# A state-space mixer with a mixture of experts: the gating product of a channel tile, and the transposes of the finished result, each set one step later

**Profiler page.** The page is one execution under the profiler, slowest core; times in us unless marked ns, Lnnn a source line. Parts: engine busy times, 40 slices in busy tenths (PEclk is TensorE's granted clock), DMA queues, the critical chain, the costliest instruction groups (busy, mean ns, idle before and its releaser), DMA issues.

```text
span 1338.7 us, 21783 instructions
## 1 busy us (share of the span) xinstructions
PE 1136.0 (85%) x7363; PEld 720.7 (54%) x7363; DVE 1039.4 (78%) x1614; ACT 724.5 (54%) x1204; POOL 796.8 (60%) x447
## 2 busy tenths in 40 slices
PE   6777767866786666788999799999999999999995
PEld 2222222322332222376777587787777778777773
DVE  3889899989898899846678346677677878887873
ACT  5545645564556343443221136666667777776772
POOL 1888887888778968512255336565555546545543
PEclk8889899889888889889999899999999999999997
DMA  3600410152015202233435338899899999999993
GB/s 131 238 18 19 180 79 30 62 186 83 34 40 182 97 28 88 69 122 48 65 54 172 47 64 249 256 257 252 248 257 289 305 292 299 300 296 296 289 283 47
DMA packets 56567, 212.60 MB, mean 159 GB/s; under 512 B 7728, under 2 KB 7856, under 8 KB 45504
## 3 DMA queue, kind: packets, MB, share of 16 engines
q1 hardware_dynamic: 33920, 160.53, 34.1%
q0 software_dynamic: 22304, 49.82, 19.1%
q10 hardware_dynamic: 288, 1.57, 0.3%
HBM read 173.62 MB, written 38.27 MB: 158 GB/s over the span
## 4 chain that ended last, share of the span: by engine, by line
PE 45%; DVE 24%; DMA 10%; issue 10%; POOL 7%; ACT 4%; DVEq 0%; ACTq 0%; POOLq 0%
PE pu L1082 23%; PE py L1097 11%; DVE dA L1247 8%; DMA out<-yb,meta 8%; DVE hc L1257 4%; PE yp L1026 4%; DVE hp L1247 3%; POOL dBu L593 3%; PE tp L1106 2%; POOL out L670 2%; DMA xg<-rows_dram,tok_of 2%; DVE stat L1168 1%; DVE in_tile L1524 1%; PE yp L1009 1%; PE pp L952 1%
## 5 line engine op out<-in xcount | busy, mean ns | idle before, releaser
L1082 PE MATMUL pu<-xT,up_hl 128*128 128x256 f16 (+3 forms) x4608 | 457.2, 261 | 21.8 <-ACT xT L878 10.7
L1082 PEld LDWEIGHTS pu<-xT,up_hl 128*128 128x128 f16 (+1 forms) x4608 | 416.2, 107 | 74.2 <-issue 35.8
L670 POOL DMA_INDIRECT out<-yb,meta x111 | 232.8, 2097 | 369.9 <-DVE yb L1347 223.8
L593 POOL TENSOR_TENSOR dBu<-ring,Bb 128x1024 f32<-128x1024 f32 x128 | 301.0, 2354 | 91.0 <-DVE hp L1247 72.3
L1026 PE MATMUL yp<-hc,ident 128*128 128x512 f32 x384 | 234.0, 701 | 136.8 <-DVE hc L1257 136.6
L1247 DVE TENSOR_TENSOR_SCAN dA<-dA,dBu 128x512 f32<-128x512 f32 x192 | 229.4, 1216 | 32.4 <-POOL dBu L593 23.8
L786 ACT ACTIVATE dA<-ring,negA 128x512 f32<-128x512 f32 x256 | 168.7, 684 | 134.3 <-DVE hc L1257 134.1
L1097 PE MATMUL py<-dn_hl,a_hl 128*128 128x512 f16 (+1 forms) x999 | 226.2, 379 | 0.0
L1026 PEld LDWEIGHTS yp<-hc,ident 128*128 128x128 f32 x384 | 70.8, 217 | 279.6 <-DVE hc L1257 249.8
L1317 DVE SCALAR_TENSOR_TENSOR up_hl<-up_raw,up_hl 128x704 f16<-128x704 f32 x200 | 176.7, 884 | 14.4 <-ACT up_hl L852 14.1
L852 ACT ACTIVATE up_hl<-up_raw 128x704 f16<-128x704 f32 x200 | 155.1, 778 | 8.8 <-DVE yv L1215 8.8
(11 more groups left out here) (185 smaller groups left out, 987.8 us busy)
## 6 DMA issues: line engine op xcount, KB each, us to landing
up_raw<-in_upT SPq DMA_DIRECT2D x50, 1408.0 KB, 7.9
dn_raw<-in_downA SPq DMA_DIRECT2D x50, 512.0 KB, 5.9
Bb<-bc_dram SPq DMA_DIRECT2D x16, 1024.0 KB, 4.7
Cb<-bc_dram SPq DMA_DIRECT2D x16, 1024.0 KB, 6.5
dn_raw<-in_downB SPq DMA_DIRECT2D x50, 192.0 KB, 7.7
out<-xs SPq DMA_DIRECT2D x16, 256.0 KB, 2.0
rows_dram<-row SPq DMA_DIRECT2D x16, 256.0 KB, 2.0
xg<-rows_dram SPq DMA_DIRECT2D x8, 512.0 KB, 3.9
```

What stands on the lines that cost most here:

```text
L593: pool.tensor_tensor(dBu[:, s, :, :], src, Bb[:, bass.ds(q * 4 + 2 * s, 2), :], ALU.mult).then_inc(dbu_ready, 1)
L670: pool.indirect_dma_start(out=out[:, :], out_offset=bass.IndirectOffsetOnAxis(ap=meta[:, b.m + t, 1:2], axis=0), in_=yb[:, b.s, t, :], in_ ...
L1082: mm = pe.matmul(pu[c][0:m, half * TB:half * TB + b.w], up_hl[:, b.s, w, k, half * I + at:half * I + at + m], xT[:, b.x, v * KT + k, 0:b.w ...
```

**Timings so far.**

| what | value |
|---|---|
| time, median of 3 | 1341.94 us (1339.52 to 1342.73) |
| the profiled execution's own time | 1340.75 us |
| its span | 1338.7 us |
| granted TensorE clock, mean | 0.939 |
| PE (matmul) busy | 1136.0 us, 85% |
| DVE busy | 1039.4 us, 78% |
| POOL busy | 796.8 us, 60% |
| ACT busy | 724.5 us, 54% |
| DVE on the chain that ended last | 24% of the span |
| PE on that chain | 45% of the span |

**Task.**

```python
# x: (4, 512, 512), ctx: (4, 512, 256); one layer
z = layernorm(x).swapaxes(1, 2)
# selective scan over 512 steps, 512 channels, 16 states
xin = einsum('ed,bld->bel', in_proj_w, ctx)
u = silu(causal_conv4(xin) + conv_b)
x_dbl = einsum('ke,bel->bkl', x_proj_w, u)       # dt_lo (16), Bm (16), Cm (16)
delta = softplus(dt_proj_w @ dt_lo + dt_proj_b)
def step(state, d_t, B_t, C_t, u_t):
    state = state * exp(d_t[..., None] * A) + (d_t * u_t)[..., None] * B_t[:, None, :]
    return state, einsum('ben,bn->be', state, C_t)
y = (scan(step) + D * u) * silu(z)               # "gating" is the product with silu(z)
x = x + y.swapaxes(1, 2)
# 16 experts, grouped top-4 routing, and a shared expert
h = layernorm(x)
cw = combine_weights(h, gate_w)
x = x + sum_e cw[:, e] * (swiglu(h @ up[e].T) @ down[e].T) + swiglu(h @ shared_up.T) @ shared_down.T
```

**Change tried.** Two instructions move in program order; no instruction is added or removed. On VectorE the gating of tile n-1 stood in the first group of tile n after the C product of that group's second state; now it stands after the C product of its third state. On TensorE the transposes stood between the second and the third sum of a group, ahead of the next in-projection; now they follow the third sum.

```diff
@@ TensorE, scan of a tile, one group q @@
                     add(q, 1)
                     if e == 0:
-                        if b:
-                            turn_y(b - 1, q, 1)
                         if b + 1 < NB and not last(q):
                             in_proj(b + 1, q + 1, 1)
                     if e == 1 and b + 1 < NB and first(q):
                         x_proj(b + 1, range(0, 2))
                     add(q, 2)
+                    if e == 0 and b:
+                        turn_y(b - 1, q, 1)
@@ VectorE, scan of a tile, one group q @@
                         if r == 1:
                             between(q)
+                        if r == 2 and n and q == 0:
+                            gated(n - 1)
                     after(q)
 
                 def between(q):
-                    if n and first(q):
-                        gated(n - 1)
                     if b + 1 < NB:
                         if e == 0:
                             conv(b + 1, q, 1)
```

**Predicted.** VectorE was taken to set the pace in the scan, with GpSimd close behind. About 13 us of gain less about 8 us of loss made 5 us less, from 1342 to 1337 us, between 1331.5 and 1342.5 us.

**Effect.** Run time stayed within half a per cent, down by 0.49%.

| what | before | after |
|---|---|---|
| time, median | 1341.94 us (1336.99 to 1343.66, 7 runs) | 1333.90 us (1331.72 to 1336.35, 7 runs) |
| ratio of times | | 0.9951, 95% interval 0.9932 to 0.9970 |
| span of the profiled execution | 1338.7 us | 1333.5 us |
| DVE busy | 1039.4 us | 1041.8 us |
| last gating starts at | 560.07 us | 556.99 us |

What follows compares the result with a forecast made beforehand.

Steps and rivals of the forecast that it cites:

- the reason of that wait: At the scan's 15 gatings VectorE idles 17.4 us because the previous tile's last product must come from GpSimd and be added by TensorE.
- The wait that stays: At the longest gating waits in the scan, 1.5 us was to be left standing.
- The worth of the freed wait: At the scan's gatings, fourth scan and third C product fill about 1.8 us of each wait; gain about 13 us.
- GpSimd was to take 2 to 3 us of the gain: In an entry's last tile and b = 3's first, some gain becomes waits for GpSimd's products: 2 to 3 us off.
- The late transposes: In first tiles of b = 1 to 3 the addition to x waits for transposes; loss about 8 us.
- The net: Over the whole kernel, gain 13 minus loss 8 gives 5 us less, from 1342 to 1337 us.
- The strongest way to a slower kernel: GpSimd leaves 5 us of gain; transposes cost 8, next sums 2: 1347 us; slower by over 0.3% had chance 0.14.

**Why the prediction was right in its sum, and where two of its terms were not.**

The main cause of the gain is the new place of the gating, VectorE's product of a tile's finished sum with silu(z). Moved alone, it took the kernel from 1339.94 to 1330.93 us (ratio 0.9948), while TensorE's transposes of the finished result, moved alone, made it slower, 1349.28 us (ratio 1.0073). VectorE's wait at the gating fell from 17.4 to 1.6 us, because TensorE was still adding up the tile when VectorE came to the gating, and VectorE now does a scan and a product meanwhile. The forecast was 1337 us, between 1331.5 and 1342.5 us; the measured 1333.90 us lies inside.

The prediction gave as the reason of that wait that the tile's last product must come from GpSimd and be added by TensorE. Only the second half held VectorE up. In the kernel before, ahead of the gating that began at 343.98 us:

```profile
335.30 1.28 POOL L577 TENSOR_TENSOR hp<-hp,Cb 128x512 f32<-128x512 f32 x1
...
340.11 2.07 PE L1026 MATMUL yp<-hc,ident 128*128 128x512 f32 x2 [4.58 <-DVE hc L1257]
...
341.97 1.91 PE L1009 MATMUL yp<-hp,ident 128*128 128x512 f32 x2
```

GpSimd's product was ready at 336.58 us. TensorE added it only behind the first sum of the new tile, as that sum stands ahead of it in program order. At all 15 gatings the product was ready before that first sum had ended. Adding it ahead of that sum was not tried.

- **The wait that stays: right.** The prediction let 1.5 of the 17.4 us stand; 1.6 us stood.
- **The worth of the freed wait, forecast as 13 us of time: too large.** In the trace of the whole change the tiles outside the first ones of a batch entry, with the last gating, gave 11.3 us; with the gating alone moved, which cost the first tiles 3.8 us, the scan got 7.3 us shorter. In the eight third and fourth tiles of the batch entries 8.92 us of waits became 9.45 us of time, and in the second tile of b = 3 2.21 us became 1.60 us. But in the second tiles of b = 0, 1 and 2, 4.69 us of waits became a net loss of 0.57 us. The one of b = 0 lost 1.66 us, which goes with TensorE's lower clock level in that execution; with the gating alone moved it ran its first sums at the higher level, and kept its length. The other two gave only 0.02 and 1.07 us. The step that failed is that VectorE alone set the pace there. In these tiles TensorE goes from the first sums through the x-projection of the next entry, ScalarE copies the result, and the third and fourth decay of the second group stand behind that copy in ScalarE's queue. A VectorE that comes earlier waits for that decay: 1.52, near 0 and 1.00 us before, and 3.23, 1.61 and 1.55 us after. The same tile of b = 3, which has no next entry and so no x-projection, did gain.

ScalarE's wait in front of that copy, 60 to 575 us, in the kernel before and then after the change (total us, times, longest):

```profile
ACT xdbl L730 <- PE pp L952: 10.2, 3, 5.2
```

```profile
ACT xdbl L730 <- PE pp L952: 16.3, 3, 6.9
```

It grew by 6.1 us. Counted from the tile's first C product, ScalarE comes to the copy 2.7 and 2.8 us sooner for b = 1 and 2, and TensorE's result only 0.0 and 1.1 us sooner; for b = 0 ScalarE comes as before and the result 1.7 us later, with TensorE granted 0.50 at the first sums. With this copy set behind the decays, the second tile of b = 0 got 3.58 us shorter, which shows the mechanism there; for b = 1 and 2 the wait only moved on in ScalarE's queue (0.48 and 0.40 us shorter).

- **GpSimd was to take 2 to 3 us of the gain: as a wait for its products it took less.** VectorE's waits for them stayed at 8.8 and 8.5 us. The fourth tiles of b = 0, 1 and 2, in each of which VectorE waits 1.8 us for such a product, gained 2.02, 1.38 and 1.35 us, where their gatings had waited 2.21, 1.78 and 1.78 us. GpSimd got its fourth scan earlier, too, as forecast (a wait of 1.23 us, not 4.04). Two losses beside GpSimd are seen: in the first tile of b = 3 the gating's 0.69 us went into the next wait for a product, which grew from 0.42 to 1.21 us, and in the second tile of b = 3 VectorE's row subtraction took 1.54 us instead of 0.79 us (see the last section).
- **The late transposes, forecast to cost 8 us: right in sum.** The first tiles of b = 1, 2 and 3, with the step to the next tile, grew by 3.02, 4.63 and 0.70 us, 8.35 us in all. Group by group, 0.25, 0.85, 0.85 and 1.9 us of waiting for the transposes was forecast; measured were 0, 0.69, 0.84 and 1.66 us for b = 1, and 0, 0.85, 0.94 and 3.02 us for b = 2, whose last group met TensorE at the lower of its two clock levels (granted 0.50). In b = 3 the loss of 0.7 us is near the forecast 0.5 us, but waits for GpSimd hid less of it than forecast: they fell by only 0.23 us (3.34 to 3.11 us), while two additions came to wait 0.88 and 0.59 us. The gating's 0.69 us of wait went as well, and the last addition had waited before, 1.63 us for its transposes and now 1.66 us.
- **The net:** the forecast of 5 us less came from a gain and a loss that were to be 13 and 8; the trace of the scan shows about 11.3 and 8.4, if the last gating's 0.8 us is counted with the gain. The times fell by 8.0 us in the medians, 6.6 us by the ratio, and the profiled executions by 3.1 us in the scan; single traces differ by a few us through TensorE's clock and the expert part, so the rest isn't assigned to a step. That the forecast came within 3.1 us of the median is in part luck: by the terms as the trace has them, the change would be worth 2.9 us, less than forecast, and the times fell by more.
- **The strongest way to a slower kernel** was that GpSimd takes up most of the freed waits. It didn't; what took up a part was the chain through TensorE and ScalarE.

The Trainium skill, "PSUM — Partial Sum Buffer", section "Engine vs sequencer instructions", says that the queues of ScalarE, VectorE and GpSimd are strictly first in, first out, and that matmuls run in program order. The traces agree: VectorE waited 3.23 us for a decay that needed nothing from the x-projection and stood behind its copy, and TensorE added a product that had long been ready only behind the sum ahead of it.

**What to carry to other kernels.**

A wait in front of an instruction is worth its length only where no other chain ends at the same place: for each stage, ask which other engine's result comes next, and how long after. When an instruction is moved out of a wait, look at what stands behind it in every in-order queue that it feeds: with the gating alone moved, TensorE stood 3.42 us at the transposes, which need the gating's result, and the in-projection behind them came late. Weigh each part of a change by itself, too: the transposes' move alone cost 0.7%, and with the gating moved the runs show no gain from it (ratio 0.9948 without it, 0.9951 with it). And moving work behind the last sum puts it on the path of whoever reads it, unless that engine has something of its own to do in between.

**What the hardware showed that was not expected.**

**TensorE's clock decides about single tiles.** The second tile of b = 0 has no transposes of the edit ahead of it, yet in the traces it took 2.19 us longer with the transposes alone moved and 1.66 us longer with the whole change. The window from 77.9 to 80.1 us, before and then after the change (columns: window, length, busy us and instructions of PE, PEld, DVE, ACT and POOL, granted clock, DMA share, GB/s), each followed by the first sum of that tile:

```profile
77.90:80.10 2.20, 2.03 (x5) 0.98 (x6) 1.83 (x3) 1.03 (x2) 1.96 (x1) 1.00 0.03 7
```

```profile
78.07 1.13 PE L1026 MATMUL yp<-hc,ident 128*128 128x512 f32 x2 [1.73 <-DVE hc L1257]
```

```profile
77.90:80.10 2.20, 2.16 (x3) 1.13 (x4) 2.20 (x3) 1.15 (x2) 1.84 (x1) 0.50 0.02 7
```

```profile
77.94 2.08 PE L1026 MATMUL yp<-hc,ident 128*128 128x512 f32 x2 [3.21 <-DVE hc L1257]
```

Granted 1.00, at 2.4 GHz, a sum took 1.13 us after 1.73 us of idle time; granted 0.50, at 1.2 GHz, it took 2.08 us after 3.21 us. With the transposes alone the same sums ran at 0.50 after 1.41 us of idle time, so the gap just ahead doesn't settle it. The level also sets what a gating waited before: about 0.4 us (once 0.7 us) where the two sums ahead of it ran at 1.00, 2.1 to 2.2 us where they ran at 0.50, and in between where the level changed during them. The prediction took the waits as fixed numbers.

**VectorE's row subtraction and GpSimd's C product hold each other up.** The kernel before, then after, second tile of b = 2:

```profile
348.06 0.80 DVE L1228 TENSOR_TENSOR row<-xn,row 128x512 f16<-128x512 f32 x1
348.26 1.72 POOL L577 TENSOR_TENSOR hp<-hp,Cb 128x512 f32<-128x512 f32 x1
```

```profile
349.68 1.27 POOL L577 TENSOR_TENSOR hp<-hp,Cb 128x512 f32<-128x512 f32 x1
349.75 1.75 DVE L1228 TENSOR_TENSOR row<-xn,row 128x512 f16<-128x512 f32 x1
```

Whichever of the two began first had the shorter length, and the other took 0.45 us more (GpSimd) or 0.95 us more (VectorE). With the whole change GpSimd's product comes first in the second tiles of b = 1, 2 and 3, where this subtraction took 0.86, 0.80 and 0.79 us before and 1.68, 1.75 and 1.54 us after. For b = 1 and 2 the wait for a decay that follows, 1.61 and 1.55 us, takes this up. The Trainium skill, "SBUF — State Buffer", section "Who interferes with whom", says that a VectorE instruction with two inputs in SBUF, the on-chip state buffer, contends with a GpSimd instruction that reads SBUF, and that the order of issue decides which of them waits; this trace agrees. The C products, which read one input from PSUM, kept their 0.67 us beside GpSimd.
